# Routing softmax of a GNN + mixture-of-experts kernel: one pass with running maxima and sums in place of a maxima pass and a sums pass, and two instructions moved in the attention loop

## The chip, the cores and the metric

The kernel runs on 1 core of a Trainium2 chip, as one program. The metric is the device time of one execution in microseconds (us). Before the change the median of 3 runs is 11862.72 us (11862.46 to 11869.38).

## The reference, cut to what matters

The program computes a three-layer graph attention network over 6250 nodes and 106250 edges, and then a mixture of four experts over the same nodes, whose gates come from a second, small graph attention ("routing") over 131072 random edges and one loop for each node. The changed part is mostly the routing:

```python
h = (x_flat @ W_gat).reshape(M, HEADS, NUM_EXPERTS)          # 4 heads x 4 experts = 16 numbers a node
a_src = (h * att_src).sum(-1); a_dst = (h * att_dst).sum(-1)  # 4 + 4 numbers a node
e = leaky_relu(a_src[src] + a_dst[dst], negative_slope=0.2)
e_max = segment_max(e, dst)
ee = exp(e - e_max[dst])
denom = segment_sum(ee, dst)
alpha = ee / (denom[dst] + 1e-16)
agg = segment_sum(h[src] * alpha[:, :, None], dst) + b_gat    # then layer norm, top 2 of 4, softmax
```

The attention of the three layers has the same form, with 8 heads of 32 numbers: scores are dot products of query and key, their maxima over each target node are subtracted before the exponential, and weighted values are summed over the edges of a node.

## The kernel before, in words

**Tiles of edges.** Nodes stand in 50 tiles of 128. Edges are sorted by the tile of their target ("owner") and padded, so that a group of edge tiles (2 of 128 in routing, 4 in attention) has one owner. Routing has 1120 edge tiles, taken 8 at a time in 140 steps. Attention has 1024 edge tiles, 8 at a time in 128 steps for each of three layers. The first layer's code has names with `attend_first`, the two others run the same code in a loop under `attend`.

**Engines.** Each phase is a block in which every engine runs its own instruction stream. `steps` writes a loop body that is unrolled 4 times, and `st.real(d)` with `st.n(d)` makes an engine work on step n+d in the body of step n. What one engine has done is counted in semaphores (`f.sem`), and `f.at(sem, n)` is the count after step n. `drain` waits until an engine's earlier instructions have written. The order on each engine is the order of the text: nothing reorders.

**Routing, pass one (`route_maxima`).** GpSimd (POOL) gathers 8 times 128 rows of `h_table` (20 numbers each: 16 of h and 4 of a_src) per step, by an index that SyncE (SP) brings. TensorE (PE) makes for every edge tile a 128 x 512 array in PSUM: first a mask (0 where the edge has this node as target, -1e30 elsewhere), then the four heads' a_src of the 128 edges added to it in float32 (four matmuls, each recorded as two). VectorE (DVE) reduces each array to 128 x 4 maxima (L1636) and merges them into `gm_all`, a table of all nodes, at the owner's columns (L1652). ScalarE (ACT) keeps the gathered rows in SBUF (`g_all`, L1660).

**Routing, pass two (`route_sums`).** With all maxima known, DVE builds two one-hot arrays for every step from the target rows (`one_hots`, L894 and L895), PE brings a_dst and the maxima from nodes to edges (three bfloat16 parts, L1822), DVE forms the exponent (L1766 to L1770), ACT takes the exponential (L1806), DVE scales the rows (L1781), PE sums them by node (L1831), and DVE adds the sums into `gs_all` at the owner's columns (L1790). `route_gates` then divides, normalises and ranks.

**Attention (`attend`).** It already works in one pass with running maxima and sums. In the body of step n, DVE ends with: scores of the second half (L1015), `accumulate(1)` for step n-2 (L1029), the reduce of `shift` for step n-1 (L1091, which needs PE's `brought`), the scan of running maxima for step n (L1098, which needs a transposition by PE, `s_turned`), and the weighting of the gathered values (L1105, which needs ACT's exponential, `weighed`). PE brings minus the scores into PSUM (L1205) just ahead of the maxima (L1207); then it transposes the one-hots (L1213), and then the scores (L1220), for which it waits for `shifted` of the step before. ACT's exponential (L1147) waits for `added` of `accumulate(1)` and for `shifted`.

## Time and profile before

| | |
|---|---|
| median of 3 runs | 11862.72 us |
| the profiled execution: its own time | 11873.01 us |
| its span | 11871.3 us |
| TensorE matmul busy | 9119.7 us, 77% |
| VectorE busy | 7490.4 us, 63% |
| ScalarE busy | 3607.0 us, 30% |
| GpSimd busy | 6276.7 us, 53% |
| mean granted clock of TensorE | 0.895 of full speed |

The span is one execution, from its first to its last instruction. Phases follow one another with a barrier between them, so that the time is the sum of the phases. In each phase the engines work side by side, and an engine's share of the whole span says little about a phase. Granted clock 1.0 is 2.4 GHz, 0.5 is 1.2 GHz. Busy matmuls overlap each other in the records, so the pace of a row of matmuls is read from starts, not from the mean duration of one.

### The profile page before, as it was taken

How to read it: one execution, taken by the hardware profiler on the slowest of the kernel's cores; microseconds unless marked ns; L12 is line 12 of the kernel's file. 1: busy time of each engine (PE TensorE's matmuls, PEld its weight loads, DVE VectorE, ACT ScalarE, POOL GpSimd, SP SyncE). 2: the span in 40 equal slices, each digit the busy share in tenths (PEclk: the TensorE clock that was granted, in tenths of full speed). 3: DMA queues.
4: the chain of work that ended last, by engine and by line, in shares of the span. 5: the costliest groups of instructions: out<-in, count | busy, mean ns of one | idle time of the engine just before them, and what ended most of it. 6: DMA issues, size and time to landing. Idle time of an engine off the chain costs nothing. (4 is left out here: it accounts for less than half of the span.)

```text
span 11871.3 us, 214078 instructions
## 1 busy us (share of the span) xinstructions
PE 9119.7 (77%) x59287; PEld 7648.1 (64%) x59287; DVE 7490.4 (63%) x16010; ACT 3607.0 (30%) x8325; POOL 6276.7 (53%) x6340
## 2 busy tenths in 40 slices
PE   0000768998797799998977999989268988999799
PEld 0000547777685577776855777768168888888687
DVE  6701668888665788886657888855556665544322
ACT  0000445555323455553234555532000000000122
POOL 0876756666456566664565666645157777000000
PEclk9999979999899899998998999989589999555799
DMA  1001466666313577773136777721222238211101
GB/s 36 19 2 47 149 174 197 199 197 196 95 47 114 175 205 206 206 205 82 46 126 179 205 207 205 205 69 43 79 49 34 35 34 33 37 39 40 40 29 44
DMA packets 887778, 1285.17 MB, mean 108 GB/s; under 512 B 322701, under 2 KB 617741, under 8 KB 886963
## 3 DMA queue, kind: packets, MB, share of 16 engines
q0 software_dynamic: 340992, 678.58, 24.0%
q1 hardware_dynamic: 485730, 552.53, 15.1%
q10 hardware_dynamic: 60880, 52.10, 1.3%
q8 instruction: 64, 1.05, 0.0%
q14 instruction: 112, 0.91, 0.0%
HBM read 1150.60 MB, written 299.18 MB: 122 GB/s over the span
## 5 line engine op out<-in xcount | busy, mean ns | idle before, releaser
L988 POOL DMA_INDIRECT attend_kv<-kv_table,attend_stage x2048 | 2043.2, 998 | 1031.2 <-issue 1001.7
L988 POOL DMA_INDIRECT attend_first_kv<-kv_table,attend_first_stage x1024 | 1021.5, 998 | 577.8 <-issue 554.8
L1616 POOL DMA_INDIRECT maxima_gb<-h_table,maxima_stage x1120 | 1065.5, 951 | 368.7 <-issue 326.4
L1676 PEld LDWEIGHTS maxima_spread_ps<-ident,maxima_gb 128*128 128x128 f32 x8960 | 1194.8, 193 | 42.8
L1676 PE MATMUL maxima_spread_ps<-ident,maxima_gb 128*128 128x128 f32 x8960 | 1197.1, 277 | 0.0
L1177 PE MATMUL attend_sums_ps<-attend_kv,attend_to_node 128*128 128x264 f32 x4096 | 1153.0, 429 | 31.6 <-DVE attend_kv L1105 21.1
L159 POOL DMA_INDIRECT gnn_edges<-gnn_rec_kept,gnn_pos_kept x832 | 887.6, 1067 | 281.8 <-issue 268.2
L1636 DVE TENSOR_REDUCE maxima_mt<-maxima_spread_ps 128x4 f32<-128x512 f32 x1120 | 701.4, 683 | 453.6 <-PE maxima_spread_ps L1676 380.7
L1177 PEld LDWEIGHTS attend_sums_ps<-attend_kv,attend_to_node 128*128 128x128 f32 x4096 | 793.0, 203 | 187.4 <-issue 48.7
L1167 PE MATMUL attend_q_ps<-attend_qs,attend_to_edge 128*128 128x256 bf16 x6144 | 838.6, 291 | 74.6 <-ACT attend_to_edge L1128 73.5
L1167 PEld LDWEIGHTS attend_q_ps<-attend_qs,attend_to_edge 128*128 128x128 bf16 x6144 | 627.7, 106 | 273.1 <-issue 110.7
L1015 DVE TENSOR_REDUCE attend_sg<-attend_kv 128x32 f32<-128x1024 f32 x512 | 624.6, 1220 | 52.8
L1011 DVE TENSOR_TENSOR attend_kv<-attend_q_ps,attend_kv 128x1024 f32<-128x1024 f32 x512 | 621.0, 1213 | 34.5 <-DMA attend_kv<-kv_table,attend_stage 34.5
L841 PE MATMUL project_first_xT_ps<-ident,project_first_xm 128*128 128x128 f32 x400 | 53.5, 278 | 738.2 <-DVEq L805 738.1
L1105 DVE TENSOR_TENSOR attend_kv<-attend_kv,attend_sums_ps 128x1056 f32<-128x1056 f32 x512 | 610.2, 1229 | 0.8 <-ACT attend_sums_ps L1147 0.8
L1177 PE MATMUL attend_first_sums_ps<-attend_first_kv,attend_first_to_node 128*128 128x264 f32 x2048 | 596.3, 441 | 15.7 <-DVE attend_first_kv L1105 10.3
L1673 PE MATMUL maxima_spread_ps<-maxima_other,maxima_ident 128*128 128x512 bf16 x1120 | 430.8, 385 | 169.3 <-DMA maxima_gb<-h_table,maxima_stage 94.8
L1862 POOL TENSOR_TENSOR gates_rstd<-gates_var,power 128x50 f32<-128x50 f32 x1 | 8.4, 8364 | 975.5 <-DVE gates_var L1895 975.5
L841 PEld LDWEIGHTS project_first_xT_ps<-ident,project_first_xm 128*128 128x128 f32 x400 | 46.9, 145 | 738.5 <-issue 738.3
L159 POOL DMA_INDIRECT gat_edges<-project_share_rec,project_share_pos x424 | 422.4, 996 | 173.0 <-issue 135.2
L1831 PE MATMUL route_sum_ps<-route_wv,route_to_node 128*128 128x20 f32 x2240 | 501.0, 381 | 1.6 <-DVEq L1792 1.6
L1192 PE MATMUL attend_small_ps<-attend_tops,attend_to_node 128*128 128x8 f32 x4096 | 500.9, 258 | 0.0
(461 smaller groups left out, 19936.8 us busy)
## 6 DMA issues: line engine op xcount, KB each, us to landing
kv_table<-project_kp SPq DMA_DIRECT2D x100, 780.0 KB, 3.6
group_sums<-attend_acc SPq DMA_DIRECT2D x512, 132.0 KB
attend_to_edge<-gnn_rows SPq DMA_DIRECT2D x256, 256.0 KB
kv_table<-project_first_kp SPq DMA_DIRECT2D x50, 780.0 KB, 3.4
maxima_dst_rows<-gat_rows SPq DMA_DIRECT2D x140, 256.0 KB, 3.4
route_dst_rows<-gat_rows SPq DMA_DIRECT2D x140, 256.0 KB, 3.3
group_sums<-attend_first_acc SPq DMA_DIRECT2D x256, 132.0 KB, 1.9
attend_first_to_edge<-gnn_rows SPq DMA_DIRECT2D x128, 256.0 KB, 4.7
```

The costliest lines, as they stand in the source:

```text
L159: pool.indirect_dma_start(out=T.edges, out_offset=bass.IndirectOffsetOnAxis(ap=pos[:, t:t + 1], axis=0), in_=rec[:, t, :], in_offset=None, ...
L988: pool.indirect_dma_start(out=kv[r][:, t, :], out_offset=None, in_=k.KT, in_offset=bass.IndirectOffsetOnAxis(ap=stage[r][:, t:t + 1], axis=0),
L1011: V.tensor_tensor(x, q_ps[:, a, :, :], x, ALU.mult).then_inc(multiplied, 1)
L1015: return V.tensor_reduce(sg[st.n_slot(2)][:, a * B:a * B + B, :].rearrange("p t h -> p (t h)"), kv[r][:, a * B:a * B + B, 0:D].rearrange(" ...
L1105: V.tensor_tensor(x, x, w.unsqueeze(3).to_broadcast([P, B, HEADS, HD + 1]), ALU.mult).then_inc(weighted, 1)
L1167: op = T_.matmul(q_ps[:, a, t % B, :], to_edge[r][:, t * P:(t + 1) * P], qs[st.n_slot(2, 1)][:, a, c * D:(c + 1) * D], start=(c == 0), sto ...
L1177: op = T_.matmul(sums_ps[:, a, 0:AW], to_node[r][:, t, :], kv[r][:, t, D:KV], start=(t % B == 0), stop=(t % B == B - 1))
L1192: op = T_.matmul(top_ps[:, t, :], to_node[r][:, t, :], tops[:, t, :], start=first, stop=first or t == S - 1)
L1616: pool.indirect_dma_start(out=gb[r][:, t, :], out_offset=None, in_=k.HT, in_offset=bass.IndirectOffsetOnAxis(ap=stage[r][:, t:t + 1], axis ...
L1636: V.tensor_reduce(mt[r][:, t // 2, t % 2, :], spread_ps[:, t, :].rearrange("p (h e) -> p h e", e=P), AX.X, ALU.max).then_inc(reduced, 1)
L1676: op = nc.tensor.matmul(spread_ps[:, t, h * P:(h + 1) * P], gb[r][:, t, GW + h:GW + h + 1].to_broadcast([P, P]), k.ident[:], start=False, ...
L1831: op = nc.tensor.matmul(sum_ps[:, t // 2 * ROW:(t // 2 + 1) * ROW], to_node[r][:, t, :], wv[r][:, t, :], start=(t % 2 == 0), stop=(t % 2 = ...
```

## The change

The two routing passes become one (`route_flash`), in which maxima and sums run along the sorted edges as they do in attention:

- The masks, the one-hots and their transposition are made as in attention: ACT turns the broadcast target rows into `to_edge` (Abs, Relu), makes the mask `other` from it (a third activation over 128 x 1024), and copies the transposed `to_node` out of PSUM. DVE's two one-hot instructions go.
- a_src reaches the maxima as three bfloat16 parts, which the table now holds (a row of `h_table` has 26 words in place of 20). PE transposes them (`aT`) and selects a head and tile by a matmul with `choose`: 128 columns in bfloat16, for each head and each tile.
- The PSUM arrays are taken by pairs of tiles: DVE has 4 reduces of 128 x 1024 a step in place of 8 of 128 x 512.
- Running maxima and sums are scans along a step's four pairs (`run`, `acc`). At each new owner a large negative `resets` or a zero `keep` starts them afresh. ACT takes the exponentials of the drops (four small ones), packs both and stores them to `routed_sums` (`GT`), 128 rows for every pair.
- `route_gates` fetches for each of the 50 node tiles its last group (`bring`, 25 transfers from SP and 25 from ACT), and adds the node's own loop edge.
- `route_inputs` writes the table with one transfer at its end, not with two small ones in each round. `spread_edges` and `rank_edges` prepare `fresh`, `resets` and `end` for routing too.

In attention the reduce of `shift` stands ahead of `accumulate(1)` on DVE, and PE's matmul with minus the scores stands ahead of the matmuls that take the maxima to the nodes.

On VectorE in the loop of attention, from the last parts of the maxima to the weighting, there stood before:

```order
L1079 TENSOR_TENSOR attend_mn<-attend_mn 128x16
L1081 TENSOR_TENSOR attend_mn<-attend_mn 128x16
L1015 TENSOR_REDUCE attend_sg<-attend_kv 128x32
L1029 REGISTER_ALU
L1029 SCALAR_TENSOR_TENSOR attend_acc<-attend_acc,gnn_same,attend_sums_ps 128x264
L1091 TENSOR_REDUCE attend_shift<-attend_small_ps 128x64
L1094 REGISTER_ALU
L1098 SCALAR_TENSOR_TENSOR attend_run<-attend_resets,attend_small_ps 64x128
L1105 TENSOR_TENSOR attend_kv<-attend_kv,attend_sums_ps 128x4x264 x2
```

and there stands now, on the same engine at the same place:

```order
L1087 TENSOR_TENSOR attend_mn<-attend_mn 128x16
L1089 TENSOR_TENSOR attend_mn<-attend_mn 128x16
L1023 TENSOR_REDUCE attend_sg<-attend_kv 128x32
L1097 TENSOR_REDUCE attend_shift<-attend_small_ps 128x64
L1037 REGISTER_ALU
L1037 SCALAR_TENSOR_TENSOR attend_acc<-attend_acc,gnn_same,attend_sums_ps 128x264
L1102 REGISTER_ALU
L1106 SCALAR_TENSOR_TENSOR attend_run<-attend_resets,attend_small_ps 64x128
L1113 TENSOR_TENSOR attend_kv<-attend_kv,attend_sums_ps 128x4x264 x2
```

The accumulation has moved from ahead of the `shift` reduce to between that and the scan.

On VectorE in the loop of the new routing pass a whole step is this (`back` is what PE brought to the edges, `terms` the exponents, `whole` the parts of the maxima):

```order
L1694 TENSOR_REDUCE flash_big<-flash_spread_ps 128x4
L1715 TENSOR_TENSOR flash_wv<-flash_gb,flash_wv 128x32x4
L1693 REGISTER_ALU
L1694 TENSOR_REDUCE flash_big<-flash_spread_ps 128x4
L1721 COPY flash_fresh_sums<-flash_acc 128x20
L1722 REGISTER_ALU
L1723 COPY flash_fresh_sums<-flash_sums_ps 128x20x4
L1726 REGISTER_ALU
L1727 SCALAR_TENSOR_TENSOR flash_acc<-flash_keep,flash_fresh_sums 128x100
L1733 REGISTER_ALU
L1734 ISA
L1734 SCALAR_TENSOR_TENSOR flash_run<-gat_resets,flash_big 128x20
```

These rows are its second half up to the scan of the maxima. Behind the last reduce stand the two scans, one for the sums of step n-2 and one for the maxima of step n; the merge of the maxima (six more small instructions) follows and closes the step.

On TensorE in the same loop, from the transposition of the table's parts to the last spread, there stands:

```order
L1874 MATMUL flash_aT_ps<-flash_identb,flash_edge_parts 96x128
L1880 MATMUL flash_back_ps<-flash_whole,flash_to_edge 128x24 x8
L1856 REGISTER_ALU
L1859 MATMUL flash_spread_ps<-flash_other,flash_minus 128x512
L1862 MATMUL flash_spread_ps<-flash_aT,flash_choose 128x128 x4
L1859 MATMUL flash_spread_ps<-flash_other,flash_minus 128x512
L1862 MATMUL flash_spread_ps<-flash_aT,flash_choose 128x128 x4
L1891 MATMUL flash_sums_ps<-flash_wv,flash_to_node 128x20 x8
L1856 REGISTER_ALU
L1859 MATMUL flash_spread_ps<-flash_other,flash_minus 128x512
L1862 MATMUL flash_spread_ps<-flash_aT,flash_choose 128x128 x4
```

Between two spreads stand the sums of step n-2, in float32; the matmul with `back` stands ahead of the third spread and behind the transposition, which waits for ACT's copy.

The diff, cut to its core:

```diff
+def route_flash(nc, k, T):
...
+                    pool.wait_ge(scaled, f.at(scaled, s, back=R))
...
+                def reduce(st, g):
+                    n = st.n()
+                    dve.wait_ge(spread, f.at(spread, n, g))
+                    V.tensor_reduce(big[:, :, 1 + g], spread_ps[:, g % 2, :, :], AX.X, ALU.max).then_inc(reduced, 1)
...
+                def accumulate(st):
+                    n, r = st.n(-2), st.slot(-2)
+                    V.tensor_copy(fresh_sums[:, :, 0], acc[st.slot(-3)][:, :, PAIRS])
+                    dve.wait_ge(summed, f.at(summed, n))
+                    V.tensor_copy(fresh_sums[:, :, 1:PAIRS + 1], sums_ps[:, 0:PAIRS * COLS].rearrange("p (g c) -> p c g", c=COLS))
+                    dve.drain()
+                    dve.wait_ge(dropped, f.at(dropped, n))
+                    dve.wait_ge(packed, f.at(packed, n, back=R))
+                    V.tensor_tensor_scan(acc[r][:].rearrange("p c g -> p (c g)"), keep[st.n_slot(2, -2)][:].rearrange("p c g -> p (c g)"),
+                                         fresh_sums[:].rearrange("p c g -> p (c g)"), 0.0, ALU.mult, ALU.add).then_inc(added, 1)
...
+                def body(st):
+                    if st.real():
+                        V.tensor_copy(big[:, :, 0], run[st.slot(-1)][:, :, PAIRS])
+                        reduce(st, 0)
+                        reduce(st, 1)
+                    if st.real(-1):
+                        form(st)
+                    if st.real():
+                        reduce(st, 2)
+                    if st.real(-1):
+                        scale(st)
+                    if st.real():
+                        reduce(st, 3)
+                    if st.real(-2):
+                        accumulate(st)
+                    if st.real():
+                        dve.drain()
+                        merge(st)
...
+                        act.wait_ge(fell, f.at(fell, n))
+                        act.wait_ge(added, f.at(added, n, back=2))
+                        left = keep[st.n_slot(2, -1)][:].rearrange("p (h x) g -> p h x g", x=X)
+                        for g in range(PAIRS):
+                            op = A.activation(left[:, :, :, 1 + g], fall[st.n_slot(2, -1)][:, g, :].unsqueeze(2).to_broadcast([P, GH, X]), ACT.Exp,
+                                              bias=T.fresh[:, ds(n * PAIRS + g, 1)])
+                        op.then_inc(dropped, 1)
+                    if st.real(1):
+                        n, r = st.n(1), st.slot(1)
+                        act.wait_ge(gathered[r], st.turn(1) * (16 * G) + 16 * G)
+                        act.wait_ge(turned, f.at(turned, n, back=2))
+                        A.copy(edge_parts[st.n_slot(2, 1)][:].rearrange("p (t x) -> p t x", t=G), low_parts(r)).then_inc(parted, 1)
...
+                        A.activation(to_edge[r][:], to_edge[r][:], ACT.Relu, bias=k.ones[:, 0:1], scale=-1.0).then_inc(hot, 1)
+                        act.wait_ge(turned, f.at(turned, n))
+                        act.wait_ge(spread, f.at(spread, n, PAIRS - 1, back=2))
+                        A.copy(aT[st.n_slot(2, 1)][:], aT_ps[0:G * K, 0:P]).then_inc(copied, 1)
...
+                        act.wait_ge(formed, f.at(formed, n))
+                        act.wait_ge(summed, f.at(summed, n, back=2))
+                        A.activation(wv[st.n_slot(2, -1)][:, :, :, EXPERTS], terms[st.n_slot(2, -1)][:], ACT.Exp).then_inc(weighed, 1)
...
+                        A.activation(other[st.n_slot(2, 1)][:], to_edge[r][:], ACT.Abs, bias=far[:], scale=NEG).then_inc(others, 1)
...
+                def spread_up(st, g):
+                    n = st.n()
+                    slot = st.n_slot(2)
+                    if g == 0:
+                        pe.wait_ge(others, f.at(others, n))
+                        pe.wait_ge(copied, f.at(copied, n))
+                    pe.wait_ge(reduced, f.at(reduced, n, g - 2) if g >= 2 else f.at(reduced, n, g + 2, back=1))
+                    away = other[slot][:, g * 2 * P:(g + 1) * 2 * P].unsqueeze(1).to_broadcast([P, 2, 2 * P])
+                    for half in range(2):
+                        T_.matmul(spread_ps[:, g % 2, 2 * half:2 * half + 2, :], minus[:], away, start=True, stop=False)
+                        for h in range(2 * half, 2 * half + 2):
+                            for t in range(2):
+                                op = T_.matmul(spread_ps[:, g % 2, h, t * P:(t + 1) * P], choose[0:G * K, (2 * g + t) * GH + h, :], aT[slot][:],
+                                               start=False, stop=(h % 2 == 1 and t == 1))
+                    op.then_inc(spread, 1)
+                def body(st):
+                    if st.real():
+                        spread_up(st, 0)
+                        spread_up(st, 1)
+                    if st.real(1):
+                        n = st.n(1)
+                        pe.wait_ge(parted, f.at(parted, n))
+                        pe.wait_ge(copied, f.at(copied, n, back=1))
+                        T_.transpose(aT_ps[0:G * K, 0:P], edge_parts[st.n_slot(2, 1)][:], identb[:]).then_inc(turned, 1)
+                    if st.real(-1):
+                        n, r = st.n(-1), st.slot(-1)
+                        pe.wait_ge(merged, f.at(merged, n))
+                        pe.wait_ge(formed, f.at(formed, n, back=1))
+                        for t in range(G):
+                            op = T_.matmul(back_ps[:, t * 6 * GH:(t + 1) * 6 * GH].rearrange("p (c x) -> p c x", c=3), to_edge[r][:, t * P:(t + 1) * P],
+                                           node_parts(whole[r], t // 2), start=True, stop=True)
+                        op.then_inc(fetched, 1)
+                    if st.real():
+                        spread_up(st, 2)
+                    if st.real(-2):
+                        n, r = st.n(-2), st.slot(-2)
+                        pe.wait_ge(scaled, f.at(scaled, n))
+                        pe.wait_ge(hot_copied, f.at(hot_copied, n))
+                        pe.wait_ge(added, f.at(added, n, back=1))
+                        for t in range(G):
+                            op = T_.matmul(sums_ps[:, t // 2 * COLS:(t // 2 + 1) * COLS], to_node[r][:, t, :],
+                                           wv[st.n_slot(2, -2)][:, t, :, :].rearrange("p h x -> p (h x)"), start=(t % 2 == 0), stop=(t % 2 == 1))
+                        op.then_inc(summed, 1)
+                    if st.real():
+                        spread_up(st, 3)
+                    if st.real(1):
+                        n, r = st.n(1), st.slot(1)
+                        pe.wait_ge(hot, f.at(hot, n))
+                        pe.wait_ge(hot_copied, f.at(hot_copied, n, back=1))
+                        for t in range(G):
+                            op = T_.transpose(hot_ps[:, t * P:(t + 1) * P], to_edge[r][:, t * P:(t + 1) * P], identb[:])
+                        op.then_inc(hot_turned, 1)
...
-                        act.dma_start(rows_of(k.HT, s), tab[g][:]).then_inc(stored[g], 16)
+                act.wait_ge(split, 1)
+                act.dma_start(k.HT.rearrange("(n p) r -> p n r", p=P), k.h_all[:]).then_inc(tables, 16)
...
-                    if st.real(-2):
-                        accumulate(st, 1)
                     if st.real(-1):
                         dve.wait_ge(brought, f.at(brought, n))
                         dve.wait_ge(weighed, f.at(weighed, n, back=1))
                         V.tensor_reduce(shift[:], m_ps.rearrange("p t c h -> p t h c"), AX.X, ALU.add).then_inc(shifted, 1)
+                    if st.real(-2):
+                        accumulate(st, 1)
...
+                        pe.wait_ge(shifted, f.at(shifted, n, back=1))
+                        T_.matmul(m_ps[:, :, 3, :], minus_ident[:], sg[st.n_slot(2, -1)][:], start=True, stop=True)
                         if not first:
...
-                        T_.matmul(m_ps[:, :, 3, :], minus_ident[:], sg[st.n_slot(2, -1)][:], start=True, stop=True)
```

## Rows read from the trace of the kernel before

**Rows 1.** By stretch: length, busy PE, PEld, DVE, ACT, POOL, clock, DMA, GB/s.

```profile
1578.00:3141.00 1563.00, 1390.49 (x9726) 1096.09 (x9727) 1345.92 (x2687) 863.53 (x1920) 1021.50 (x1024) 0.93 0.65 187
3980.00:5500.00 1520.00, 1372.27 (x9856) 1095.10 (x9856) 1278.03 (x2309) 864.64 (x1921) 1021.62 (x1024) 0.93 0.68 193
...
8692.00:10141.00 1449.00, 1280.97 (x10080) 1215.01 (x10080) 879.39 (x1964) 45.68 (x141) 1065.51 (x1120) 0.98 0.38 34
10141.00:11083.00 942.00, 920.97 (x5600) 827.48 (x5600) 442.29 (x1415) 33.50 (x142) 0.00 (x0) 0.50 0.13 39
```

**Rows 2.** Timeline of GpSimd in the maxima pass: start, duration, idle before.

```profile
9500.02 0.94 POOL L1616 DMA_INDIRECT maxima_gb<-h_table,maxima_stage  x1 [0.30 <-issue]
```

**Rows 3.** Timeline of TensorE in the maxima pass.

```profile
9503.77 0.38 PE L1673 MATMUL maxima_spread_ps<-maxima_other,maxima_ident 128*128 128x512 bf16 x1
9503.98 1.05 PE L1676 MATMUL maxima_spread_ps<-ident,maxima_gb 128*128 128x128 f32 x8
```

**Rows 4.** Timeline at both clocks: start of the maxima pass, the sums pass, attention.

```profile
8708.40 1.92 PE L1676 MATMUL maxima_spread_ps<-ident,maxima_gb 128*128 128x128 f32 x8
10501.24 3.60 PE L1831 MATMUL route_sum_ps<-route_wv,route_to_node 128*128 128x20 f32 x16
4700.11 1.93 PE L1192 MATMUL attend_small_ps<-attend_tops,attend_to_node 128*128 128x8 f32 x16
4704.71 2.20 PE L1167 MATMUL attend_q_ps<-attend_qs,attend_to_edge 128*128 128x256 bf16 x12
4708.07 1.48 PE L1167 MATMUL attend_q_ps<-attend_qs,attend_to_edge 128*128 128x256 bf16 x12
```

**Rows 5.** Groups by line over the span: busy us, mean ns of one.

```profile
L1636 DVE TENSOR_REDUCE maxima_mt<-maxima_spread_ps 128x4 f32<-128x512 f32 x1120 | 701.4, 683 | 453.6 <-PE maxima_spread_ps L1676 380.7 <-issue 71.8
L1126 ACT ACTIVATE attend_to_edge<-attend_to_edge,attend_minus_p 128x1024 bf16<-128x1024 bf16 x256 | 291.0, 1137 | 81.0 <-issue 81.0
L1133 ACT CAST attend_to_node<-attend_hot_ps 128x1024 f32<-128x1024 bf16 x256 | 253.9, 992 | 0.0
L1149 ACT ACTIVATE attend_scaled_down<-attend_acc,attend_drop 128x33 f32<-128x33 f32 x2048 | 460.1, 307 | 0.0
L1768 DVE SCALAR_TENSOR_TENSOR route_terms<-route_terms 128x32 f32<-128x32 f32 x140 | 26.9, 192 | 10.8 <-issue 0.4
```

**Rows 6.** Timeline of one attention step, from `brought` to the weighting.

```profile
4717.30 0.33 PE L1205 MATMUL attend_small_ps<-attend_sg,attend_minus_ident 128*128 128x64 f32 x2
4717.47 0.35 PE L1207 MATMUL attend_small_ps<-attend_mn,attend_to_edge 128*128 128x24 bf16 x8
4717.67 0.61 PE L1213 MATMUL attend_hot_ps<-attend_identb,attend_to_edge 128*128 128x128 bf16 x8
4718.08 0.48 DVE L1029 SCALAR_TENSOR_TENSOR attend_acc<-attend_acc,gnn_same,attend_sums_ps 128x264 f32<-128x264 f32 x1
4718.48 0.42 DVE L1091 TENSOR_REDUCE attend_shift<-attend_small_ps 128x64 f32<-128x256 f32 x1
4718.99 0.27 PE L1220 MATMUL attend_small_ps<-ident,attend_sg 128*64 128x128 f32 x1 [0.71 <-DVE attend_shift L1091]
4719.01 0.23 ACT L1147 ACTIVATE attend_sums_ps<-attend_shift 128x64 f32<-128x64 f32 x1 [2.26 <-DVE attend_shift L1091]
4719.30 0.41 DVE L1098 TENSOR_TENSOR_SCAN attend_run<-attend_resets,attend_small_ps 64x128 f32<-64x128 f32 x1 [0.41 <-PE attend_small_ps L1220]
4719.64 2.38 DVE L1105 TENSOR_TENSOR attend_kv<-attend_kv,attend_sums_ps 128x1056 f32<-128x1056 f32 x2
```

**Rows 7.** Waits of VectorE from 4000 to 5480: us in total, times, longest.

```profile
DVE attend_run L1098 <- PE attend_small_ps L1220: 57.3, 127, 0.6
DVE attend_shift L1091 <- PE attend_small_ps L1207: 52.9, 50, 1.2
```

**Rows 8.** Queues from 8355 to 8712: packets, MB, share of 16 engines.

```profile
q10 hardware_dynamic: 21600, 13.63, 12.6%
```

**Rows 9.** Timeline of SyncE in `finish`.

```profile
8212.89 0.88 SPq L1293 DMA_DIRECT2D finish_sums<-group_sums  x2
```

485 lines of the change are left out of this document (233 added, 252 removed).

## The prediction

> **What bounds the kernel now.** I read the busy times by stretch first. They show three layers of attention of about 1520 us each, a maxima pass of 1449 us and a sums pass of 942 us [rows 1]. The two routing passes are 2391 us of a span of 11871 us. Between them lies no other work, so what one pass costs in their place is the whole question.
>
> The maxima pass takes 1449 / 140 = 10.35 us a step. GpSimd's timeline shows what sets that: a gather lasts 0.94 us with 0.30 idle ahead of it, so 1.25 us each and 10.0 us for the eight of a step [rows 2]. TensorE needs for one edge tile 0.21 us for the 512 columns of the mask and 0.89 for the heads (eight records in 1.05, the last one's latency off), 8.8 us a step [rows 3], at a clock of 0.98. It is close behind, but the gathers set the pace.
>
> The sums pass takes 942 / 140 = 6.7 us a step. TensorE is busy in 921 of its 942 us, at a clock of 0.50, which is 1.2 GHz, throughout [rows 1]. Its work is narrow: sixteen records of 20 columns take 3.60 us [rows 4]; the same kind of sixteen takes 1.93 us in attention, at 2.4 GHz [rows 4].
>
> In attention VectorE is busy 1278 of 1520 us, 10.0 of 11.9 us a step [rows 1]. What it waits for is TensorE: 57.3 us in 127 waits ahead of the scan (0.45 each) and 52.9 us in 50 waits ahead of the `shift` reduce (1.06 each) [rows 7].
>
> **The new routing pass, engine by engine.** First the work of one step.
>
> GpSimd: the same eight gathers, 10.0 us [rows 2], with rows of 104 bytes in place of 80. I take them at the same price. The maxima pass as a whole, which these gathers set, ran at 10.35 [rows 1], and that is the floor of the new pass.
>
> TensorE at 2.4 GHz: the eight masks are 8 x 0.21 = 1.7 us [rows 3]. The heads are 32 matmuls of 128 bfloat16 columns. The one-hot transpositions are of that shape: eight in 0.61 us with the last one's latency of about 0.2 in it, 0.055 each [rows 6]. That gives 1.8 us. The sums are sixteen records at 0.11, 1.8 us [rows 4]. `back` (as L1207, eight in 0.35), the transposition of the parts and the eight one-hots are 0.3 and 0.45 us [rows 6]. Together 6.0 us. At 1.2 GHz the float32 records take 0.21 in place of 0.11 (1.92 us for eight against 1.05, [rows 3, 4]), so twice all this: 11.9 us.
>
> VectorE: a reduce costs 0.42 for 256 elements [rows 6] and 0.68 for 512 [rows 5], so 1.21 for 1024, about 1.15 from start to start; four are 4.6 us. `form` is a reduce of 192 (0.35) and three small ones at 0.19 [rows 5], with drains 1.1 us. `scale` is 0.2, the accumulation with a scan of 100 (the scan of 128 takes 0.41, [rows 6]) 0.85, the merge with nine small instructions and their drains 1.65, the copy and the last drain 0.2. Together 8.6 us.
>
> ScalarE: three activations of 1024 at 1.14 and a copy of 0.99 [rows 5] are 4.4 us. Fourteen small instructions at 0.22 (L1149's 2048 fill 460.1 us, 0.225 each, [rows 5]) are 3.1; a transfer's issue is 0.4 [rows 9]. With drains and registers 8.3 us.
>
> So no engine alone needs more than 10.0 us at 2.4 GHz. Now the loop through the engines, from the moment when the merge of step n-1 is done (time 0). TensorE has by then made spreads 0 and 1 of step n. It has to transpose the parts of n+1 first, and these come from ScalarE, which starts the body with four exponentials of the merge's `fell` (0.9 us) and then copies the parts (0.25). So TensorE resumes at 1.15 and has `back` done at 1.5. Then spread 2 (0.87), the sums (1.8) and spread 3 (0.87) follow without a gap, to 5.0. VectorE, busy with the reduces 0 to 2 and `form` until 4.9, takes reduce 3 at 5.2, accumulates and merges: 5.2 + 1.2 + 0.85 + 1.65 = 8.9. At 2.4 GHz this loop is shorter than the gathers, and a step takes 10.35 us. At 1.2 GHz the same path is 1.75 + 1.75 + 3.5 + 1.75 = 8.75, plus 0.15 + 3.7 = 12.6 us, and it is longer than the gathers.
>
> Which clock? TensorE streams for 6.0 us of a step of 10.35 at 2.4 GHz, and stands idle from about 7.5 to 11.5, each time. The maxima pass, which has no such gap, was granted 0.98; the sums pass, dense in instructions but of 8 to 20 columns, 0.50; attention, with gaps of under 1 us and wide matmuls, 0.93 [rows 1], falling now and then (twelve matmuls in 2.20 us and in 1.48, [rows 4]). The new pass lies between: wide bursts with a long gap and narrow sums between them. I expect the clock to fall in the gap and the sums of each step and to rise in the burst of spread 3, one-hots, spreads 0 and 1. Half of the path at each level gives (10.35 + 12.6) / 2 = 11.5 us a step, and I take that. The ends, 10.35 and 12.6, stay for the range.
> The Trainium skill (TensorE: Matmul & The Clock Gate, "A second HAM failure mode: psum-queue depth-cycling") says that short idle times between groups of matmuls are enough to make the clock swing between its levels. Attention's 0.93 agrees. By that rule the pass swings in every step, as I forecast; were the gap enough to keep it low, it is the third rival.
>
> Start and end cost about 30 us: the maxima pass made its first array 16 us after its start (8692 to 8708.4, [rows 1, 4]), and three steps of lag follow. New pass: 140 x 11.5 + 30 = 1640 us. Against 2391: -751 us.
>
> **The rest of routing.** The table goes out at the end as 6400 pieces of 104 bytes. In `inputs` ScalarE's queue moved 21600 packets in 12.6% of sixteen engines' 357 us [rows 8], 33 ns each, so 6400 / 16 x 33 ns = 13 us, and with the five small splits 16 us, beside nothing. Below: nothing, if it overlaps the next phase's start; above: twice. The two stores a round that go were off VectorE's path, so nothing comes back. `resets` and `fresh` in `spread_edges` and `end` in `rank_edges`: some ten instructions, two of some 2500 elements, 10 us. In `route_gates` 25 fetches on each of two queues: two issues take 0.88 us [rows 9], so 11 us, and five register loads each, for which I take as long again, less the wait for weights that was there; then some ten more instructions over 200 to 1000 elements, 8 us. Together 24, between 15 and 45. All this: +50 us.
>
> **The two moves in attention.** In [rows 6] the accumulation stands at 4718.08, `shift` at 4718.48, then VectorE is idle for 0.41 while TensorE transposes, and the scan begins at 4719.30. `brought` came from matmuls over by 4717.82. With `shift` first, at 4718.08, the transposition starts 0.40 earlier, the accumulation (0.40) covers it, and the scan starts at about 4718.95. What is late next is the exponential: it waits for the accumulation too, now the last of the two, and is done at 4718.95 + 0.3, while the scan, started at once, is over at 4719.3. So some 0.08 of the gain may go there: 0.33 us a step. Where `shift` waits (50 of 127 steps) the matmul with minus the scores, now 0.2 to 0.3 us earlier and off the path from `merged`, gives back about the same. At its new place it lengthens the way to `topped`'s answer by 0.22, where VectorE has its second multiplication of 1.2 us to do. Queued behind it is nothing but TensorE's own row. 3 x 128 x 0.33 = 127 us. Bounds: nothing, if TensorE or the gathers take over, and 0.45 x 384 = 173.
>
> **Sum.** -751 + 50 - 127 = -828 us. From the profiled execution's 11873.0 us: 11045. The median of the runs lies 10 us below that execution, so I predict 11035 us.
>
> **Rivals.**
> 1. The clock stays high and the gathers set the pace. For it: the burst of seven full-width groups, and the loop of 8.9 us has slack; against it: the long gap. 140 x 10.35 + 30 = 1479 in place of 1640: 10875 us.
> 2. The clock stays at 1.2 GHz, as in the sums pass. For it: the sums pass's 0.50 through 942 us; against it: spreads are 512 and 128 columns wide, not 8 to 20. 12.6 to 13.3 us a step: 11190 to 11290 us.
> 3. The attention moves give nothing, since another wait comes in their place (the exponential behind the accumulation, or TensorE's queries): 11162 us.
> 4. Slower than before. ScalarE, TensorE and VectorE hand each other work four times a step; if the order makes them take turns, so that TensorE's 11.9 us at 1.2 GHz and VectorE's 8.6 add up, a step is 20.5 us and the pass 2900: +509 where I have -751, so 12295 us. It decides from 17.4 us a step on ((2391 + 127 - 50 - 30) / 140). Against it: spreads 0 and 1 run beside the merge, and the reduces beside spread 2 and the sums.
>
> **Chances.** Forecast (10.8 to 12.1 us a step) 0.46; rival 1 0.21; rival 2 0.20; rival 3 0.08; rival 4 0.05. The range of 10850 to 11320 us holds the first four nearly whole; it leaves out rival 4 and tails. A measurement of this kernel tells 0.2% (24 us) from no change. Faster 0.94, within 0.2% 0.01, slower 0.05.
>
> **What would show it.** The new pass's stretch should be 1600 to 1700 us at a granted clock between 0.6 and 0.9; GpSimd's gathers 1.25 us apart with a wait in nearly every step (rival 1: none, and the clock near 1; rival 2: clock 0.5). VectorE should wait once a step, ahead of the fourth reduce, for spread 3. TensorE should wait once, ahead of the transposition of the parts. Attention's layers should be some 42 us shorter each, with the wait ahead of the scan gone and none above 0.1 us ahead of the weighting. The prediction is wrong if the small instructions of VectorE or ScalarE cost more than read here (a loop that is long at 2.4 GHz too), if gathers of 104 bytes are slower, or if the stores and fetches of `routed_sums` show above 60 us outside the pass.

## The result, and the profile after

The changed kernel takes 11127.99 us, median of 4 runs (11113.29 to 11130.49), against 11865.58 us for the kernel before in the same measurement (11862.46 to 11869.38). The ratio is 0.9376, 95% interval [0.9359, 0.9392]: 6.2% faster, 738 us by the medians. The forecast was 11035 us in a range of 10850 to 11320.

Busy time by stretch of the changed kernel: the three layers of attention, then the new routing pass (`flash`). Columns as in [rows 1].

```profile
1555.00:3124.00 1569.00, 1390.37 (x9728) 1100.05 (x9728) 1363.14 (x2704) 863.75 (x1920) 1024.18 (x1024) 0.92 0.66 187
3932.00:5420.00 1488.00, 1358.03 (x9856) 1090.08 (x9856) 1292.78 (x2320) 864.82 (x1921) 1024.06 (x1024) 0.94 0.69 198
6233.00:7715.00 1482.00, 1353.25 (x9856) 1086.47 (x9856) 1292.53 (x2320) 864.83 (x1921) 1024.05 (x1024) 0.94 0.70 198
8592.00:10299.00 1707.00, 1353.20 (x10220) 1075.17 (x10220) 1084.66 (x2810) 904.59 (x2381) 1060.47 (x1120) 0.68 0.40 35
```

The same stretches of the kernel before, from each layer's first instruction to its last; its two routing passes are the last two of [rows 1].

```profile
1557.00:3143.00 1586.00, 1391.30 (x9728) 1096.45 (x9728) 1363.14 (x2704) 863.53 (x1920) 1021.50 (x1024) 0.92 0.65 185
3960.00:5497.00 1537.00, 1372.27 (x9856) 1095.10 (x9856) 1293.85 (x2320) 864.64 (x1921) 1021.62 (x1024) 0.92 0.67 191
6310.00:7845.00 1535.00, 1370.55 (x9856) 1093.17 (x9856) 1293.35 (x2320) 864.85 (x1921) 1021.57 (x1024) 0.92 0.67 192
```

Read so: routing went from 2385 us (8693.6 to 11078.4) to 1707, which is 678 less and not the 751 forecast; attention's layers lost 17, 49 and 53 us, 119 in all, where 127 were forecast. The rest of routing cost 60 us, of which the rows below show the two larger parts.

The changed kernel around the start of `flash` and the start of `gates` (timeline: start, duration, line, idle before and its releaser).

```profile
8570.82 0.39 ACTq L1592 DMA_DIRECT2D h_table<-h_all  x1
8591.95 0.07 DVE L1676 MEMSET flash_run<- 128x20 f32 x1 [21.57 <-PEq L117]
...
10327.53 0.37 DVE L1968 TENSOR_TENSOR gates_tops<-gates_last,dst_term 128x200 f32<-128x200 f32 x1 [29.96 <-DMA gates_last<-routed_sums]
```

VectorE is idle for 21.57 us while the table goes out (3.6 us stood at this boundary before), and for 29.96 us while the 50 fetches of `routed_sums` land. `inputs` is 4 us longer for its splits, `spread_edges` and `rank_edges` 9 us, `gates` 29 us in all (65.8 against 36.7).

What the engines of the new pass wait for in its steady part, 9000 to 9700: us in total, times, longest.

```profile
DVE flash_big L1694 <- PE flash_spread_ps L1862: 138.0, 68, 3.6
PE flash_aT_ps L1874 <- ACT flash_edge_parts L1797: 93.0, 58, 3.5
```

And one of its shortest steps, from the end of the merge on VectorE to the next transposition of the parts; last the sums of a step at 1.2 GHz.

```profile
9029.94 0.25 DVE L1753 TENSOR_TENSOR flash_whole<-flash_whole 128x48 f32<-128x48 f32 x1
9031.19 0.26 PE L1874 MATMUL flash_aT_ps<-flash_identb,flash_edge_parts 128*96 128x128 bf16 x1 [1.21 <-ACT flash_edge_parts L1797]
...
9031.69 0.39 PE L1859 MATMUL flash_spread_ps<-flash_other,flash_minus 128*128 128x512 bf16 x1
9032.58 1.91 PE L1891 MATMUL flash_sums_ps<-flash_wv,flash_to_node 128*128 128x20 f32 x16
...
9036.39 1.01 PE L1901 MATMUL flash_hot_ps<-flash_identb,flash_to_edge 128*128 128x128 bf16 x8 [1.00 <-ACT flash_to_node L1820]
...
9040.11 0.26 PE L1874 MATMUL flash_aT_ps<-flash_identb,flash_edge_parts 128*96 128x128 bf16 x1
...
9008.39 3.55 PE L1891 MATMUL flash_sums_ps<-flash_wv,flash_to_node 128*128 128x20 f32 x16
```

From one transposition (9031.19) to the next (9040.11) 8.9 us pass, as long as the loop of the prediction at 2.4 GHz. Not all of this step ran at 2.4 GHz: after the idle 1.00 us ahead of the one-hots, these eight took 1.01 us, against 0.61 in [rows 6]. Three steps as stretches, with the granted clock behind ScalarE's and GpSimd's busy time: this step, the one ahead of it, and another short one.

```profile
9031.19:9040.11 8.92, 7.87 (x74) 6.13 (x74) 7.61 (x21) 6.46 (x18) 4.83 (x6) 0.81 0.25 43
9018.48:9031.19 12.71, 11.16 (x74) 8.78 (x74) 8.08 (x21) 6.46 (x18) 8.96 (x10) 0.60 0.23 35
9212.43:9221.35 8.92, 6.52 (x74) 5.15 (x74) 7.61 (x21) 6.47 (x18) 4.74 (x5) 1.00 0.25 43
```

So a step takes 8.9 us when the clock is low nowhere, or only behind the fourth spread, and the longest of the steady steps take 12.7 to 12.8, with the clock at 0.60. Most steps lie between and hold both levels. What the prediction did not hold is how the levels mix and what happens late. By the starts of that transposition, a hundred steps early in the pass take 11.2 us each, and the last 39 take 14.0. The experiments are on those two numbers and on attention.

### The profile page after: what moved, and what is told of

Read it like the earlier page. It is cut to its first block and busy times, and to the rows that moved or that the text cites. A ratio compares the mean times of both kernels' runs of the same rounds, so it can differ in the third digit from the quotient of the medians.

```text
span 11123.9 us, 198804 instructions
## 1 busy us (share of the span) xinstructions
PE 8229.2 (74%) x53827; PEld 6671.1 (60%) x53827; DVE 7265.0 (65%) x15470; ACT 4434.5 (40%) x10425; POOL 6272.2 (56%) x6342
## 5 line engine op out<-in xcount | busy, mean ns | idle before, releaser
L1668 POOL DMA_INDIRECT flash_gb<-h_table,flash_stage x1120 | 1060.5, 947 | 638.3 <-issue 430.2
L1185 PE MATMUL attend_sums_ps<-attend_kv,attend_to_node 128*128 128x264 f32 x4096 | 1118.6, 419 | 32.0 <-DVE attend_kv L1113 21.8
L1694 DVE TENSOR_REDUCE flash_big<-flash_spread_ps 128x4 f32<-128x1024 f32 x560 | 673.4, 1223 | 373.9 <-PE flash_spread_ps L1862 371.4
L1862 PEld LDWEIGHTS flash_spread_ps<-flash_aT,flash_choose 96*128 96x128 bf16 x4480 | 471.7, 126 | 238.0 <-issue 185.1
L1859 PE MATMUL flash_spread_ps<-flash_other,flash_minus 128*128 128x512 bf16 x1120 | 589.1, 526 | 13.2 <-DVE flash_big L1694 10.2
L1862 PE MATMUL flash_spread_ps<-flash_aT,flash_choose 96*128 96x128 bf16 x4480 | 585.6, 271 | 0.0
L161 POOL DMA_INDIRECT gat_edges<-finish_share_rec,finish_share_pos x400 | 427.0, 1067 | 117.3 <-issue 117.3
L1202 PEld LDWEIGHTS attend_small_ps<-attend_tops,attend_to_node 128*128 128x128 f32 x4096 | 482.5, 194 | 0.0
```

The costliest lines, as they stand in the source:

```text
L161: pool.indirect_dma_start(out=T.edges, out_offset=bass.IndirectOffsetOnAxis(ap=pos[:, t:t + 1], axis=0), in_=rec[:, t, :], in_offset=None, ...
L1185: op = T_.matmul(sums_ps[:, a, 0:AW], to_node[r][:, t, :], kv[r][:, t, D:KV], start=(t % B == 0), stop=(t % B == B - 1))
L1202: op = T_.matmul(top_ps[:, t, :], to_node[r][:, t, :], tops[:, t, :], start=first, stop=first or t == S - 1)
L1668: pool.indirect_dma_start(out=gb[r][:, t * HROW:(t + 1) * HROW], out_offset=None, in_=k.HT, in_offset=bass.IndirectOffsetOnAxis(ap=stage[r ...
L1694: V.tensor_reduce(big[:, :, 1 + g], spread_ps[:, g % 2, :, :], AX.X, ALU.max).then_inc(reduced, 1)
L1859: T_.matmul(spread_ps[:, g % 2, 2 * half:2 * half + 2, :], minus[:], away, start=True, stop=False)
```

## Experiments

Each kernel ran beside the kernel before, on one chip. The chips differed: the medians of the kernel before lie between 11850.78 and 11876.87 us. The ratios to before allow for this; a difference in us between the medians of two kernels of different chips can be off by some 15 us.

### The padding's gathers

The routing table has 1120 tiles, and the edges fill some 800 of them. The rest, nearly all at its end, is padding whose edges are masked, but whose gathers all name the one row N. The gathers' queue of the changed kernel, first at 9000 to 9300, then at 9800 to 10100 (packets, MB, share of 16 engines' time):

```profile
q0 software_dynamic: 6850, 2.86, 12.8%
...
q0 software_dynamic: 5428, 2.27, 71.0%
```

A packet of the gathers takes 0.128 x 16 x 300 / 6850 = 90 ns in the first stretch and 0.71 x 16 x 300 / 5428 = 628 ns in the second, in the mean. It carries 2.86 MB / 6850 = 418 bytes in the mean, that is four rows of 104 bytes. The real edges name a repeated row too: the reference draws their sources from 8192 numbers, and the kernel clips what is above the last of the 6250 nodes to that one node, by this draw an estimated 24% of them. So 90 ns is not the price of scattered rows alone. Edit:

```diff
-                V.memset(fill[:, :, 1], float(N))
+                if type_in is None:
+                    V.tensor_copy(fill[:, :, 1].rearrange("p (a b) -> p a b", b=112),
+                                  k.iota_row[:, 0:112].unsqueeze(1).to_broadcast([P, e.tiles // 112, 112]))
...
```

> The padding edges of the routing table name 112 different source rows in turn in place of the one row N; they are masked out as before, and all else is the changed kernel. Theory A, that the last 39 steps of the new pass take 14.4 us each because gathers of one and the same row are slow (their packets 635 ns in place of 90): these steps fall to the 11.1 us of the others, 39 x 3.3 = 129 us less, about 11000 us, and the mean packet of the gathers' queue is about 90 ns to the end. Theory B, that the late steps are slow for the late index loads or the clock: the time stays at 11128 us within 25, whatever the packets do.

Measured: 11003.12 us (10993.03 to 11008.22), ratio 0.9282 [0.9266, 0.9297] to before. Queue, 9800 to 10100:

```profile
q0 software_dynamic: 6784, 2.84, 7.4%
```

52 ns a packet. The last 39 steps take 11.1 us, as all others do (11.1). So theory A holds: 125 us of the changed kernel's time by the medians, or 112 by the ratios (0.9376 - 0.9282 of 11866), are padding's gathers of one and the same row.

The other candidate was the order on SyncE's queue, since GpSimd waits there for its indices:

```profile
10006.18 0.95 POOL L1668 DMA_INDIRECT flash_gb<-h_table,flash_stage  x1 [11.40 <-DMA flash_stage<-gat_idx_v]
```

```diff
-                    sp.wait_ge(fetched, f.at(fetched, s, back=R))
-                    sp.dma_start(to_edge[r][:], ...).then_inc(rows_in[r], 16)
                     sp.wait_ge(turned, f.at(turned, s, back=R))
                     sp.dma_start(stage[r][:], T.idx_v[:, ds(s * G, G)]).then_inc(staged[r], 16)
+                    sp.wait_ge(fetched, f.at(fetched, s, back=R))
+                    sp.dma_start(to_edge[r][:], ...).then_inc(rows_in[r], 16)
```

> In the new pass SyncE issues the load of the gathers' indices ahead of the load of the one-hot rows, not behind it, so that it no longer waits for a later event of the loop. Theory C, that GpSimd's waits for these loads (179 us over 45 waits) hold the gathers back where they set the pace: 60 to 130 us less, 11000 to 11070 us, most of it in the last 39 steps. Theory A (slow packets of one row alone): these waits go and waits for the buffers take their place, 11128 us within 25.

Measured: 11138.52 us, ratio 0.9398 [0.9382, 0.9413], no different from the changed kernel's 0.9376 [0.9359, 0.9392]. GpSimd's waits in the pass, of this kernel:

```profile
POOL flash_gb L1668 <- DVE flash_wv L1715: 285.9, 93, 16.7
POOL flash_gb L1668 <- DMA flash_stage<-gat_idx_v: 1.2, 4, 0.3
```

These two rows leave out the first step. The waits for indices are gone (146.7 us before the edit), and waits for a free buffer stand in their place. The wait was a symptom: what came late was the gather's own data. The late steps changed their pattern only, to one of 22 to 27 us in every four, with the others near 12.

Did the kernel before pay for the same rows? The same edit on it:

> The kernel before, with the padding edges of the routing table naming 112 rows in turn. Its maxima pass gathers the same rows, and had the same slow packets at its end. If slow packets cost it as much as they cost the new pass (125 us), 11730 us, and the change brought no new loss. If its deeper reach ahead covers most of them (its late steps took 10.2 to 11 us, a few 13 to 18): 11810 to 11850, and the new pass lost by them what the pass before did not.

Measured: 11839.47 us against 11862.94, ratio 0.9981 [0.9971, 0.9991]. Its queue at 9800 to 10100, unedited, was nearly as slow, 0.747 x 16 x 300 / 7315 = 490 ns a packet:

```profile
q0 software_dynamic: 7315, 2.36, 74.7%
```

So the slow packets were in the trace of before, but there they cost 23 us and in the new pass 112 to 125. How I explain it: in the maxima pass little stood behind a gather, while in the new pass the parts, the transposition, `back` and the sums all hang on it. No run tests this explanation; the expectation's other candidate, that the pass before reached further ahead, stands beside it.

### The clock

The steady steps lie between 8.9 and 12.7 us. If TensorE's idle time ahead of the transposition is what lets the clock fall, work put there should hold it:

```diff
+                        for _ in range(8):
+                            T_.matmul(back_ps[:, 192:512], identb[:], choose[:].rearrange("p a b -> p (a b)")[:, 0:320], start=True, stop=True)
                         pe.wait_ge(parted, f.at(parted, n))
```

> In each step of the new pass TensorE makes 8 further matmuls of 320 bfloat16 columns, whose result nobody reads, where it otherwise stands idle ahead of the transposition of the parts: 1.1 us of work at 2.4 GHz, 2.1 at 1.2 GHz. Theory D, that the 12 to 14 us steps come of the clock falling in this gap: the granted clock of the pass rises from 0.68 to above 0.9, the first hundred steps go from 11.1 to about 10 (9.0 by the loop, 10.35 by the gathers), 80 to 130 us less, 11000 to 11050. If the clock does not rise, the filler is only more work in the way: 11130 to 11300 us.

Measured: 11010.54 us (11005.88 to 11015.19), ratio 0.9289 [0.9274, 0.9305], 117 us less by the medians (103 by the ratios) for useless work. Stretch 9000 to 9700 of the changed kernel, then of this one:

```profile
9000.00:9700.00 700.00, 585.38 (x4539) 464.65 (x4540) 478.55 (x1243) 400.36 (x1061) 472.60 (x501) 0.71 0.24 38
```
```profile
9000.00:9700.00 700.00, 598.42 (x5576) 460.85 (x5574) 530.30 (x1376) 444.15 (x1170) 520.57 (x552) 0.87 0.31 41
```

The clock went from 0.71 to 0.87 in this stretch (to 0.83 over the whole pass, where above 0.9 was expected), the gathers done in 700 us from 501 to 552, and the step from 11.2 to 10.1 us, where the gathers' 10.0 stand. That the clock, and no engine's load, made this 1.1 us of the steady step is shown: every engine had at least as much to do, and the step was shorter. Which gap lets the clock fall is not shown. In the short step shown first it stayed high over the idle 1.21 us ahead of the transposition; the slow row is the one-hots', behind the narrow sums, a spread and the 1.00 us.

### Are the gathers a floor?

In the first kernel below the eight gathers of a step are one plain load of the table's first rows; it leaves out the gathering by edge, and its output is not the reference's. The other edit, on the kernel with the padding spread, moves the transposition of the parts on TensorE behind `back` and the third spread.

```diff
-                    for t in range(G):
-                        pool.indirect_dma_start(out=gb[r][:, t * HROW:(t + 1) * HROW], ...)
+                    pool.dma_start(rows(r), k.HT[0:P * G, :].rearrange("(t p) x -> p t x", p=P)).then_inc(gathered[r], 16)
...
```

> The changed kernel, but the eight gathers of a step are one plain load of the first 1024 rows of the table: the source rows are then not those of the edges, and the output is not the reference's; all other work stands. It prices the gathers in the new pass. By the prediction (a loop of 8.9 us at 2.4 GHz and of 12.6 at 1.2, the gathers' 10.35 a floor under the first): steps of 9 to 12.6, mean about 10.8, with the clock still near 0.7, so a pass of about 1540 us and 10960 in all, of which the late steps' 14 us give most. If the gathers and not the clock held the first hundred steps at 11.1: steps near 9, 1290 us, and 10710.

Measured: 10988.59 us (10979.68 to 10995.38). Against the kernel with the padding spread (11003.12, whose gathers are all quick) that is 15 us by the medians and 17 by the ratios (0.9282 and 0.9268 [0.9253, 0.9284]), no clear difference. Stretch 9000 to 9700:

```profile
9000.00:9700.00 700.00, 584.46 (x4538) 464.18 (x4537) 478.30 (x1245) 401.10 (x1059) 54.74 (x62) 0.71 0.16 38
```

With GpSimd busy for 55 us in place of 473 every other engine did the same work in the same time: the step is 11.1 us with the gathers and without. They are no floor under a step of 11.1, not even under its 8.9 us steps. The ring of four buffers, which can even these out against the 12.7 us ones, explains that; no run changes its depth.

> On the kernel whose padding names 112 rows in turn: TensorE makes `back` of the step before and the third spread ahead of the transposition of the parts, so that it no longer waits there for ScalarE's copy of the parts with the merge already done. Theory E, that the loop through the engines (8.9 us at 2.4 GHz, ScalarE's 1.15 us of it) sets the pace at either clock: about 0.8 us a step less, 110 us, so 10890. Theory D, that the clock and the gathers set it: a shorter loop only makes TensorE stand idle longer elsewhere; 10950 to 11010.

Measured: 10915.36 us (10910.65 to 10922.35), ratio 0.9206 [0.9191, 0.9222]; 88 us less than with the padding alone, a step of 10.36. Theory E had nearly the size (0.8 us a step, 110 us) and not the way. The clean steps, those near 9 us, did not get shorter (9.0 us), but 14 of the first hundred are clean where 9 were, and the clock is 0.77 in place of 0.71:

```profile
9000.00:9700.00 700.00, 579.29 (x4926) 458.07 (x4926) 518.01 (x1347) 436.53 (x1150) 511.76 (x541) 0.77 0.25 41
```

Then the two causes were taken away together, with the padding's gathers left out by a bound as attention has it:

```diff
-                                                ).then_inc(gathered[r], 16)
+                                                bounds_check=N - 1, oob_is_err=False).then_inc(gathered[r], 16)
...
```

> Two cures at once: the gathers of the new pass leave out the padding's row N altogether, by a bound on the index as attention's gathers have it, and TensorE has the 8 further matmuls of 320 columns a step. If the two causes are separate (slow packets in the last 39 steps, a falling clock in all), the gains add: the filler alone made the first hundred steps 10.1 us each in place of 11.2, so 140 x 10.1 + 30 = 1444 in place of 1707 us for the pass: about 10865 us. If they share time (what one gives back the other takes), 10950 or more.

Measured: 10918.25 us (10910.11 to 10921.72), ratio 0.9208 [0.9193, 0.9223], between the two. GpSimd's group of gathers, 9000 to 9700, of this kernel, and then of the changed one:

```profile
L1668 POOL DMA_INDIRECT flash_gb<-h_table,flash_stage x539 | 537.3, 997 | 164.2 <-issue 163.0 <-DVE flash_wv L1718 0.6 <-DMA flash_stage<-gat_idx_v 0.6
```
```profile
L1668 POOL DMA_INDIRECT flash_gb<-h_table,flash_stage x501 | 474.3, 947 | 227.7 <-issue 184.4 <-DMA flash_stage<-gat_idx_v 24.6 <-DVE flash_wv L1715 18.7
```

A gather with a bound takes 997 ns, one without 947. With 0.30 between them eight are 10.4 us, and the step is 10.41: GpSimd waits for nothing else (1.2 us in 539 gathers). Here the gathers are the floor. The two gains alone, 125 and 117 us by the medians, would have given 10886 us, 32 less than measured; 0.05 us on each of 1120 gathers are 56 us, more than enough for that.

### All three together, and a misplaced filler

> Three edits together: the padding edges name 112 rows in turn, TensorE makes `back` and the third spread ahead of the transposition of the parts, and it has the 8 further matmuls of 320 columns (into the transposition's bank, ahead of its wait for the parts). The order alone reached 10.36 us a step, the filler alone 10.1 in the first hundred steps, and the gathers need 10.0 to 10.35: if these are the floor, 140 x 10.15 + 35 = 1456 us in place of the 1482 of the order alone, about 10890 us, and GpSimd waits nearly nowhere. If order and filler add without a floor (11.1 - 0.75 - 1.0 = 9.35): 1345 us and 10775.

Measured: 10934.39 us (10916.74 to 10961.58), ratio 0.9213 [0.9197, 0.9228]. Both expectations, 10890 and 10775, were missed: the filler gave nothing on top of the order (0.9206).

> The same three edits, with the eight gathers of a step made one plain load of the first 1024 rows of the table (the output is then not the reference's). In the changed kernel as it was the gathers cost nothing; here, if they are the floor of the kernel with the three edits, the step falls to what TensorE and VectorE need, 8.2 to 9.3 us: a pass of 1180 to 1330 us and 10610 to 10760 in all. If they are not, the time is that of the kernel with the three edits within 15 us.

Measured: 10895.66 us (10884.83 to 10900.61), ratio 0.9172 [0.9157, 0.9188], a step of 10.35 against 10.42. That is 39 us less on the same chip, where within 15 us or at least 170 less were expected. So the gathers cost something here, but they are not what holds the three edits at 10.4, and at 0.96 the clock isn't either. The kernel with the three edits, 9000 to 9700, and one of its steps on TensorE and VectorE:

```profile
9000.00:9700.00 700.00, 538.09 (x5465) 419.59 (x5461) 518.34 (x1348) 434.20 (x1144) 510.23 (x541) 0.96 0.26 41
...
9102.72 0.21 DVE L1757 TENSOR_TENSOR flash_whole<-flash_whole 128x48 f32<-128x48 f32 x1
9102.99 0.36 PE L1879 MATMUL flash_back_ps<-flash_whole,flash_to_edge 128*128 128x24 bf16 x8 [1.31 <-DVE flash_whole L1757]
9104.42 0.39 PE L1863 MATMUL flash_spread_ps<-flash_other,flash_minus 128*128 128x512 bf16 x1 [1.07 <-DVE flash_big L1698]
9105.32 1.25 PE L1888 MATMUL flash_aT_ps<-flash_choose,flash_identb 128*128 128x320 bf16 x8
9106.41 0.22 PE L1890 MATMUL flash_aT_ps<-flash_identb,flash_edge_parts 128*96 128x128 bf16 x1
9106.46 1.91 PE L1897 MATMUL flash_sums_ps<-flash_wv,flash_to_node 128*128 128x20 f32 x16
...
9109.31 1.23 DVE L1698 TENSOR_REDUCE flash_big<-flash_spread_ps 128x4 f32<-128x1024 f32 x1 [1.41 <-PE flash_spread_ps L1866]
```

With the transposition moved, the filler ahead of it is no longer in a gap: it stands between the third spread and the sums, 1.09 us (9105.32 to 9106.41), and VectorE then waits 1.41 us for the fourth spread. The gaps are now ahead of `back` (1.31) and ahead of the third spread (1.07). The same rows show why the new order could not shorten the clean step: the third spread also waits for the first reduce, which starts when the merge is over. It begins 1.5 us after the merge here (9102.93 to 9104.42), and began 1.5 us after it in the changed kernel, by the path through ScalarE (9030.19 to 9031.69). I had followed one of two paths of equal length. A filler ahead of `back` in this order wasn't tried; my estimate from these rows is a step of 9.0 to 9.1 us for the engines, with the gathers' 10.0 as the floor.

The kernel with the padding spread and TensorE's new order is thus, together with the one of bound and filler, the best version measured that computes the reference, 10915 and 10918 us, 1.8% below the changed kernel (0.9206 / 0.9376).

### The two moves in attention

> The changed kernel with the two moves in attention undone, the new routing pass kept. By the stretches of the two profiles the moves gave 17 us in the first layer and 49 and 53 in the others, 118 in all: 11246 us. If it is the new tables and pools and not the moves that shortened the layers, the time stays at 11128; by the prediction's 0.33 us a step it is 11255.

Measured: 11251.10 us (11234.22 to 11253.77), ratio 0.9489 [0.9473, 0.9505]: the moves are worth 123 us by the medians, 134 by the ratios.

Now one at a time. First only `shift` stays ahead of the accumulation on VectorE; then only the matmul with minus the scores stays early on TensorE.

```diff
 # only VectorE's move: on TensorE
-                        pe.wait_ge(shifted, f.at(shifted, n, back=1))
-                        T_.matmul(m_ps[:, :, 3, :], minus_ident[:], sg[...], start=True, stop=True)
                         if not first:
...
                         parts = high(mn[r][:]...)
+                        T_.matmul(m_ps[:, :, 3, :], minus_ident[:], sg[...], start=True, stop=True)
```

> The changed kernel with one of the two moves in attention undone: VectorE's `shift` still stands ahead of the accumulation, but TensorE's matmul with minus the scores is back behind `merged`. The two together gave 123 us. By the prediction the first move alone gives 0.40 us where `shift` does not wait (77 of 127 steps), and where it waits (50 of 127) only as much as the accumulation covered, so 60 to 80 of the 123 us: 11170 to 11190. If the first move alone does it all: 11128. If `shift` now waits in nearly every step and holds the accumulation up: 11250 or more.

Measured: 11106.90 us (11099.30 to 11130.03), ratio 0.9359 [0.9343, 0.9374].

> The changed kernel with the other move undone: the matmul with minus the scores stays early on TensorE, the accumulation is back ahead of `shift` on VectorE. By the prediction that matmul gives 0.2 to 0.3 us only in the 50 of 127 steps in which `shift` waited: 3 x 50 x 0.25 = 38 us of the 123, so about 11215. If each move alone gives nothing (the other's wait takes its place): 11250.

Measured: 11261.14 us (11241.96 to 11267.92), ratio 0.9493 [0.9477, 0.9509]. The first move alone does all of it, the second alone nothing. (That the first alone came out 21 us below both together isn't clear of the intervals. In the first layer the wait ahead of `shift` is 41.6 us with it alone and 46.9 with both, so that TensorE's move may cost a little there.) VectorE's waits, 4000 to 5400, in the order: no moves, TensorE's move only, VectorE's only, both.

```profile
DVE attend_run L1106 <- PE attend_small_ps L1228: 54.2, 120, 0.6
DVE attend_shift L1099 <- PE attend_small_ps L1215: 49.0, 48, 1.2
```
```profile
DVE attend_run L1106 <- PE attend_small_ps L1229: 53.9, 119, 0.6
DVE attend_shift L1099 <- PE attend_small_ps L1216: 49.8, 49, 1.2
```
```profile
DVE attend_shift L1097 <- PE attend_small_ps L1215: 50.1, 36, 1.5
DVE attend_run L1106 <- PE attend_small_ps L1228: 5.5, 30, 0.2
```
```profile
DVE attend_shift L1097 <- PE attend_small_ps L1216: 50.8, 36, 1.6
DVE attend_run L1106 <- PE attend_small_ps L1229: 5.5, 30, 0.2
```

The scan's wait goes with VectorE's move; the wait ahead of `shift` is the same with TensorE's move and without. The changed kernel's TensorE shows why, in a step where `shift` waits:

```profile
4705.36 1.93 PE L1202 MATMUL attend_small_ps<-attend_tops,attend_to_node 128*128 128x8 f32 x16
4707.15 3.11 PE L1185 MATMUL attend_sums_ps<-attend_kv,attend_to_node 128*128 128x264 f32 x8
4710.06 2.11 PE L1175 MATMUL attend_q_ps<-attend_qs,attend_to_edge 128*128 128x256 bf16 x12
4712.01 0.35 PE L1216 MATMUL attend_small_ps<-attend_mn,attend_to_edge 128*128 128x24 bf16 x8
...
4712.40 0.42 DVE L1097 TENSOR_REDUCE attend_shift<-attend_small_ps 128x64 f32<-128x256 f32 x1 [1.32 <-PE attend_small_ps L1216]
```

TensorE has no gap from 4705.36 to 4712.36. A matmul moved from one place of an unbroken row to another leaves the row's end where it was.

## Why the prediction was right or wrong, point by point

- **What sets the time now.** The replaced passes stood alone on the path, and the sign and the size of the gain came from them: 678 of 738 us.
- **Durations.** The reduce of 1024 was worked out as 1.21 us and takes 1.223, the reduce of 192 0.35 (0.350), the scan of 100 is 0.369, the sixteen sums 1.91 us at 2.4 GHz and 3.55 at 1.2 (1.93 and 3.60 forecast, [rows 4]).
- **The loop.** 8.9 us at 2.4 GHz is measured, with the clock at 1.00. For the 12.6 at 1.2 GHz there are steps of 12.7, but at a clock of 0.60, a fifth of their time at 2.4 GHz; a steady step at 1.2 GHz throughout isn't in the trace, so the slow end agrees in size and is not confirmed. TensorE waits ahead of the transposition of the parts, as said, in 58 of some 63 steps, and resumes 1.0 us after the merge (1.15 worked out). VectorE waits for a spread about once a step, as said (68 waits in some 63 steps, 138 us).
- **The clock.** Forecast between 0.6 and 0.9, swinging; measured 0.68 over the pass and 0.71 in its steady part, with both levels inside one step. That a little more work in the gap brings 0.87 agrees with what the Trainium skill says (TensorE: Matmul & The Clock Gate, "A second HAM failure mode: psum-queue depth-cycling"), that short idle times between groups of matmuls suffice to make the clock swing. (The prediction calls the low clock its third rival; in its list it is the second.)
- **The step that failed: the mean step of 11.5 us.** It was (10.35 + 12.6) / 2, with the gathers' 10.35 as a floor under the fast half, and the same for all 140 steps. The floor does not bind (plain load: 11.1 us with and without gathers). Without it, half the path at each level would have given (8.9 + 12.6) / 2 = 10.75; measured are 11.2. The share of the levels isn't the reason: the clock of 0.71 means 1.2 GHz for (1 - 0.71) / 0.5 = 58% of the time, and half the path at each level is 6.3 / 10.75 = 59%. So the steady step holds some 0.4 us that the prediction doesn't have and no run separates, and a floor that it has and that isn't there. The two partly cancel, and that the step came within 0.3 us is in part luck: 101 x 0.3 = 30 us less than forecast. The last 39 steps take 14.0: 39 x 2.5 = 97 us more. Together +67, and the pass is 1707 us in place of 1640. With 10 us on the rest of routing and 8 on attention that is 85 of the 93 us by which the forecast of 11035 was low. The sentence "I take them at the same price", said of the gathers, is where the late steps were lost: the instruction on GpSimd does cost the same, but when its data land was not asked. The trace of before had the answer in its DMA queues, in a stretch (9800 to 10100) that I had not read apart from the pass's mean.
- **The rest of routing, +50.** Measured 60: the table 22 with its splits where 16 stood, `spread_edges` and `rank_edges` 9 (10), `gates` 29 (24). The table and `gates` are inside the bounds that were given.
- **Attention, -127.** Measured 119 by the stretches and 123 to 134 by the kernel without the moves. The steps of the sum were uneven, though. Layers two and three gained 0.38 and 0.41 us a step (49 and 53 us, where 0.33 and 42 were forecast): there the scan's wait fell from 54.5 to 5.5 us and that ahead of `shift` stayed. In the first layer the wait ahead of `shift` grew:

Waits of VectorE in the first layer, 1600 to 3050, before and then after the change.

```profile
DVE attend_first_run L1098 <- PE attend_first_small_ps L1220: 54.5, 120, 0.6
DVE attend_first_shift L1091 <- PE attend_first_small_ps L1207: 18.9, 52, 0.4
```
```profile
DVE attend_first_shift L1097 <- PE attend_first_small_ps L1216: 46.9, 58, 1.0
DVE attend_first_run L1106 <- PE attend_first_small_ps L1229: 6.1, 31, 0.5
```

  48 us less on one, 28 more on the other: 20, against 17 measured. There the accumulation had covered part of TensorE's time, and now `shift` meets it. That the matmul with minus the scores gives something back where `shift` waits was wrong: it gives nothing.
- **The rivals.** Rival 1 (gathers set the pace, 10.35) isn't this kernel's case, but becomes it as soon as the clock is helped (10.41 with the bound). Rival 2 (1.2 GHz throughout) isn't the case either: its 12.6 us stand in single steps only, and these at a clock of 0.60. Rival 3 fell with these 123 us or more. Rival 4 (taking turns, 20.5 us) did not appear: the steady steps end at 12.7, the late ones take 14.0 in the mean.
- **What I said would show it.** The stretch of 1600 to 1700 us came out 1707. GpSimd's wait in nearly every step did not: it waited for buffers or indices in about half of them. The layers of attention came out 17, 49 and 53 us shorter, not 42 each, and a tenth of the scan's wait is left (5.5 us).

What stays open: the 0.4 us of the steady step above, which of TensorE's gaps lets the clock fall, and why the new order on TensorE raises the clock (0.71 to 0.77) without shortening a clean step. I know that it does and not by which part of the row.

## What to carry to other kernels

Price a repeated transfer where its data change, not by the pass's mean: look at the queues of the last tenth of a loop by itself, where padding lies, and give padding different addresses or a bound. When a loop's hand-offs leave TensorE short gaps, work out the step at either clock; the steps lie between the two, and the share of each level is the uncertain term of the forecast. Compare another engine's bound with the mean step and not with the fast half: here a bound of 10.0 us under a mean of 11.1 cost nothing. And before a move inside an engine's queue is given a price, look whether that queue has a gap between the old place and the new one: without one the move is worth nothing.
